# Seventeen fields looked up instead of eighteen, and block 2 turned two tiles later

**Profile.** How to read it: one execution, slowest core, us unless ns; L and a number is a source line. 1 busy time by engine, 2 the same in 40 slices (tenths; PEclk the granted TensorE clock), 3 DMA queues, 4 the chain that set the end, 5 groups by cost and what they waited for, 6 DMA issues and landing times.

```text
span 486.1 us, 6620 instructions
## 1 busy us (share of the span) xinstructions
PE 478.7 (98%) x2610; PEld 454.2 (93%) x2612; DVE 351.2 (72%) x357; ACT 215.4 (44%) x207; POOL 116.0 (24%) x102
## 2 busy tenths in 40 slices
PE   8999999999999999999999999999999999999997
PEld 5899999999999989999899999999999999999873
DVE  6788887758778865964858867768778785672665
ACT  5874544334444434344535335254434424341564
POOL 6777888778810000000000000000000000000230
PEclk9999999999999999999999999999999999999999
DMA  8367878446684571429789886423954552310000
GB/s 207 90 199 243 292 207 291 112 140 197 196 220 158 179 235 53 157 76 310 233 290 342 213 234 192 146 80 137 271 185 165 179 171 89 115 65 1 1 1 0
DMA packets 35690, 81.07 MB, mean 167 GB/s; under 512 B 6050, under 2 KB 9644, under 8 KB 35565
## 3 DMA queue, kind: packets, MB, share of 16 engines
q1 hardware_dynamic: 29361, 73.28, 48.1%
q10 hardware_dynamic: 3616, 6.75, 3.9%
q0 software_dynamic: 2688, 0.69, 1.3%
HBM read 70.41 MB, written 6.62 MB: 158 GB/s over the span
## 4 chain that ended last, share of the span: by engine, by line
PE 83%; DVE 8%; ACT 3%; DMA 2%; issue 1%; SPq 1%; ACTq 0%; DVEq 0%
PE looked L1131 12%; PE looked L1132 12%; PE looked L1133 12%; PE distance L1133 12%; PE distance L1131 12%; PE distance L1132 12%; PE looked L1099 2%; PE looked L1224 2%; DMA opB<-blocks 2%; DVE feat_lo L971 1%; PE distance L1224 1%; DVE feat L893 1%; PE tail L1105 1%; DVE feat L851 1%; DVE halves L812 1%
## 5 line engine op out<-in xcount | busy, mean ns | idle before, releaser
L701 ACT ACTIVATE w_hi<-w_raw 128x1600 fp32r<-128x1600 f32 (+2 forms) x48 | 67.0, 1395 | 161.1 <-PE distance L1133 149.7
L966 DVE TENSOR_TENSOR w_lo<-w_raw,w_hi 128x1600 fp32r<-128x1600 f32 (+4 forms) x61 | 79.7, 1325 | 79.5 <-ACT w_hi L701 79.5
L1131 PE MATMUL looked<-w_hi,feat_hi 128*128 128x400 f32 (+1 forms) x364 | 127.4, 350 | 1.8 <-DVE feat_lo L971 1.5
L1132 PE MATMUL looked<-w_lo,feat_hi 128*128 128x400 f32 (+1 forms) x364 | 125.5, 345 | 0.0
L1133 PE MATMUL looked<-w_hi,feat_lo 128*128 128x400 f32 (+1 forms) x364 | 125.3, 344 | 0.0
L1133 PE MATMUL distance<-w_hi,feat_lo 128*128 128x400 f32 (+1 forms) x364 | 125.2, 344 | 0.0
L1131 PE MATMUL distance<-w_hi,feat_hi 128*128 128x400 f32 (+1 forms) x364 | 125.1, 344 | 0.0
L1132 PE MATMUL distance<-w_lo,feat_hi 128*128 128x400 f32 (+1 forms) x364 | 124.6, 342 | 0.0
L550 POOL DMA_INDIRECT rows_b<-in_emb,table_row x84 | 106.2, 1265 | 25.6 <-issue 25.3
L971 DVE TENSOR_TENSOR feat_lo<-feat,feat_hi 128x2048 fp32r<-128x2048 f32 (+4 forms) x61 | 99.8, 1653 | 1.4 <-ACT feat_hi L703 1.4
L558 POOL TENSOR_TENSOR feat_lo<-feat,feat_hi 100x512 fp32r<-100x512 f32 x6 | 7.8, 1293 | 329.3 <-ACT feat L733 329.3
(11 more groups left out here) (150 smaller groups left out, 297.3 us busy)
## 6 DMA issues: line engine op xcount, KB each, us to landing
w_raw<-in_w SPq DMA_DIRECT2D x30, 800.0 KB, 4.9
w_raw<-in_w SPq DMA_DIRECT2D x20, 600.0 KB, 3.9
opB<-blocks SPq DMA_DIRECT2D x29, 256.0 KB, 4.5
opC<-blocks SPq DMA_DIRECT2D x7, 768.0 KB, 5.9
opB<-blocks SPq DMA_DIRECT2D x7, 512.0 KB, 7.2
blocks<-emb_t ACTq DMA_DIRECT2D x6, 512.0 KB, 3.8
opB<-blocks SPq DMA_DIRECT2D x2, 1024.0 KB, 9.0
blocks<-proj_t ACTq DMA_DIRECT2D x7, 256.0 KB, 5.3
```

Source lines behind the costliest of these rows:

```text
L701: act.activation(w_hi[0:R, s, 0:T, :], w_raw[0:R, s, 0:T, :], ACT.Copy).then_inc(w_hi_ready, 1)
L966: last = dve.tensor_tensor(w_lo[0:R, s, a:b, :], w_raw[0:R, s, a:b, :], w_hi[0:R, s, a:b, :].bitcast(fp32), ALU.subtract)
L1131: pe.matmul(out, hi, w_hi[0:R, s, q, :], start=start, stop=False)
L1132: pe.matmul(out, hi, w_lo[0:R, s, q, :], start=False, stop=False)
```

**Timings so far.**

| what | value |
|---|---|
| median of 3 runs | 487.52 us |
| the profiled execution's own time | 487.93 us |
| its span | 486.1 us |
| TensorE (PE) busy | 478.7 us, 98% |
| VectorE (DVE) busy | 351.2 us, 72% |
| ScalarE (ACT) busy | 215.4 us, 44% |
| GpSimd (POOL) busy | 116.0 us, 24% |
| indirect gathers, 84 of them | 106.2 us on GpSimd, mean 1265 ns |
| look-up matmuls into `looked`, 128 of them | 16.9 us, mean 275 ns |

**Task.**

```python
xe = emb[x + OFFSETS[None, :]]                       # (512, 39, 16)
z = jnp.max(xe, axis=2)
a = relu(relu(z @ sen_w1.T + sen_b1) @ sen_w2.T + sen_b2)
x_sen = a[:, :, None] * xe
def _bilinear_all(v, W):                             # all 741 pairs of fields
    proj = jnp.einsum('bfe,de->bfd', v, W)
    p = proj[:, I_IDX] * v[:, J_IDX]
    return p.reshape(v.shape[0], -1)
h = jnp.concatenate([_bilinear_all(xe, Wb1), _bilinear_all(x_sen, Wb2)], axis=1)   # (512, 23712)
for w, b, g, be in layers:                           # 400 outputs each
    h = relu(_bn(h @ w.T + b, g, be))                # statistics over the batch
return h @ mw3.T + mb3                               # (512, 1)
```

**Modification.** Seventeen fields are looked up and 22 gathered. The last group of look-ups holds one field. ScalarE makes the high part of part (0, 0) ahead of the last field's one-hot, and VectorE makes the product of that part ahead of collection 6. The weights of step 1 are split in high and low on VectorE, between collections 3 and 5, where ScalarE made the high part before. TensorE turns block 2 after part (2, 0) instead of after (1, 2), and projects it after (2, 1). ScalarE's order around `turn(0, 2)` stays.

```diff
-PICKED = 18
+PICKED = 17
-GROUPS = [(a, a + GROUP) for a in range(0, PICKED, GROUP)]
+GROUPS = [(a, min(a + GROUP, PICKED)) for a in range(0, PICKED, GROUP)]
@@ scalar
             for f in range(PICKED):
+                if f == PICKED - 1:
+                    early_step(0, 0)
                 act.wait_ge(distance_ready, f + 1)
...
-            early_step(0, 0)
             copy_lower(7)
             early_step(0, 1)
-            weights_high(1)
             turn(0, 1)
@@ vector
             collect(3)
             weights_low(0)
+            weights_high(1)
             collect(4)
+            weights_low(1)
             collect(5)
-            collect(6)
             early_product(0, 0)
             early_low(0, 0)
+            collect(6)
             early_product(0, 1)
             collect(7)
             early_low(0, 1)
             early_product(0, 2)
             early_product(1, 0)
             early_low(0, 2)
-            weights_low(1)
             early_low(1, 0)
@@ tensor
             early_multiply(1, 2)
-            turn(0, 2)
             early_multiply(1, 3)
             early_multiply(2, 0)
+            turn(0, 2)
+            early_multiply(2, 1)
             project(0, 2)
-            early_multiply(2, 1)
             early_multiply(2, 2)
```

**Estimate beforehand.** The prediction took TensorE, busy 98% of the span, to bound the kernel. Gaps of 2.4 and 0.9 us, less 0.2 kept of the look-up, made 3.1 us more: 490.6 us, range 489.0 to 492.2.

**Outcome.** The edit cost 0.72% of the run time.

The changed kernel takes 491.46 us (median of four runs, 490.91 to 491.57) against 487.48 us before (now four runs), a ratio of 1.0072 with a 95% interval of 1.006 to 1.0084: 4.0 us slower. The profiled execution took 491.36 us with a span of 489.5 us, against 487.93 and 486.1 before.

A forecast was written before the change was run, and what follows sets the result against it.

The forecast's parts named there:

- The gap at the turn: At block 2's new turn: TensorE idles through copy 0.60, store issue 0.44, high part 0.64 and low part 0.69, 2.4 us.
- 0.9 us more ahead of the next two-tile part: Behind step 2's second tile: product, wait and low part take 3.5 us against some 2.6 us of matmuls and projection.
- Only 0.2 us kept of the look-up: At the front: of about 1.1 us for the removed field, 0.2 stays; first block product starts near 29 us, as before.
- The product of the first tile: At the front: ran at 26.85 us, could run only slightly earlier, waiting for transferred rows issued from about 22 us on.
- the collection in front of it on VectorE: Ahead of the second part: the extra collection takes back what VectorE saves on step 1's weights.
- The gathers land before the later turn: On GpSimd: the four more gathers should land before block 2's later turn; no time was added for them.
- The sum: Whole kernel: 2.4 + 0.9 us added, less 0.2 kept of the look-up, is 3.1 us slower.
- The other side: Strongest opposing case: early product saves the whole field, later ScalarE and VectorE slack swallows the turn's gap, 486.5 us.

**Why the prediction was right in the main and short by a fifth.**

The main cause: block 2 is turned two tiles later, so its copy on ScalarE, which comes ahead of the high part of the next tile, part (2, 1), in ScalarE's order, comes 5 us later too, and no TensorE work is left to cover copy, store issue, high part and low part. That wait was 2.56 us in the profile of the change. With the turn and the projection moved alone, in the kernel before, it was 2.55 us, and that kernel took 491.99 us against 488.14 us (+3.85, some of it at a clock that had fallen behind the wait); the whole change took 491.46 against 487.48 (+3.98). With the copy put behind (2, 1)'s high part and nothing else altered, the changed kernel took 489.23 us against 488.14 (+1.1): about 3 of the 4 us are ScalarE's order.

- *The gap at the turn, forecast at 2.4 us: a copy, its store's issue, a high part and a low part in a row.* Right: 2.56 us, the rest being short pauses between engines. The rows of one copy, one issue, one high part and one low part were enough, because the order of ScalarE could be read from the program. The Trainium skill, PSUM — Partial Sum Buffer, section "Engine vs sequencer instructions", says that ScalarE's, VectorE's and GpSimd's queues are strict first in, first out. The trace agrees: the product was ready at 46.92 us, and its high part started at 50.63, behind the copy.
- *0.9 us more ahead of the next two-tile part.* Right: part (2, 2) starts 3.48 us after (2, 1) (52.04 to 55.52), where before a tile and the projection took 2.62 (46.46 to 49.08). The two gaps together, forecast at 3.3 us, are the 3.28 us that TensorE takes longer over the same matmuls, from part (1, 2) to part (3, 0).
- *Only 0.2 us kept of the look-up, because the last one-hot comes late and the first block product starts as before.* The size was about right, and this reason wrong. From the first distance product to the first block product it was 23.06 us before (6.01 to 29.07) and 22.24 us after (6.87 to 29.11), so 0.82 us was kept there; the same clock times only came about because the warm-up ran 0.94 us longer in that profile. The product of the first tile, which the forecast let start only slightly earlier, came 1.49 us earlier by this count (20.84 and 19.35), right behind VectorE's collection and without a wait for rows. The next part gave it back, at 25.66 us before (31.67) and 25.60 after (32.47): the collection in front of it on VectorE, which the forecast did name, is what takes it. Up to part (1, 2) 0.16 us is kept (35.61 and 35.45). The new front is thus worth next to nothing, and costs nothing.
- *The gathers land before the later turn.* Right for the changed kernel: TensorE goes on from 48.87 into the turn at 48.88. It is close, though. With the turn and the projection back at their old places the changed kernel waited 3.74 us ahead of the turn, for the gathers, and took 492.41 us against 488.14, so the later turn was needed for 22 gathered fields, and it only swapped one wait for another.
- *The sum, 3.1 us.* Measured 4.0: the sum is where the forecast fell short. Its own terms came out at 3.1 in the profile, 3.28 us more from part (1, 2) to part (3, 0) and 0.16 kept ahead of that. It stopped ahead of step 4, the first step behind the hand-made ones, which comes 0.28 us later still (its wait is 0.90 us for 0.62). The two profiles are 3.43 us apart: 0.86 us lie before the first distance product, behind a longer warm-up whose matmuls the change does not touch, and 0.83 come back behind step 4, 0.64 of them a wait near 238 us that is gone. The half microsecond from there to the 4.0 of the medians is of the size by which the kernel before differs between two series of its own runs (487.48 and 488.14 us), and no run settles it.
- *The other side: the early product saves the field, and slack swallows the gap.* There was too little slack. With the first chain opened fully (ScalarE's copy behind the high parts of both (2, 1) and (2, 2)), the changed kernel still took 492.35 us against 488.39. Step 4 started 1.60 us late, by block 2's rows from memory, which come late by the same turn, and its first tile took 3.75 us instead of 2.24, since the clock fell behind the wait.

**What to carry to other kernels.**

When work moves on one engine, read the programs of the engines that receive it: an instruction that stays where it was in an in-order queue now waits longer, and everything behind it waits too, however ready it is. Price the move by the first ready instruction behind the moved one, then look for the second reader (here SyncE's queue and the rows for step 4) before calling the chain mended. The Trainium skill, Perfetto Trace Analysis, section "Optimization Strategy", advises looking for the gaps on the bounding engine and the semaphore that ends each; here that names VectorE's low part, and only the engine two steps back shows that the order on ScalarE was the cause.

**What was not expected of the hardware.**

A single idle of TensorE of 2.3 to 3.7 us was followed in the profiles of three kernels by matmuls at half rate: spacing 0.33 us for 0.18, granted clock 0.50 where it was 1.00 (1.2 for 2.4 GHz), for some 3 us, after waits of 2.55 us (the turn moved alone), 3.74 (the changed kernel with the turn at its old place) and 2.35 (with ScalarE's copy behind both high parts). In the profile of the change a wait of 2.56 us left the clock at 1.00. The Trainium skill, TensorE: Matmul & The Clock Gate, section "What's actually happening", says the throttled clock is the default and activity releases it. The half-rate stretches after an idle agree with that. The two waits of 2.55 and 2.56 us with different outcomes show that the length of the idle alone does not decide it here. Of the timed runs of the change the one with a mean clock below 1 (0.997) was the fastest, 490.91 us, so the fallen clock is not what made the change slow. In the three other kernels it is part of the time.

The warm-up at the start varied too: 14 matmuls took 4.89 us before and 5.83 after, 5.99, 5.71 and 4.70 us in the three kernels that share the change's front, and 4.62 in the one with the turn moved alone, which has the old front. Their weight loads stand 0.43 us apart up to 4.59 us before and up to 6.30 us after, and closer behind that before; the profile gives a granted clock of 1.00 for both, so the cause is not shown. With it the first distance product stands at 5.77 to 7.03 us, so that the start of everything moves by up to 1.3 us from run to run.

Two gathers on GpSimd took 2.22 and 2.31 us where most took 0.94, at 19.58 and 23.36 us after the change, beside the two weight operations that VectorE now does there (20.70 to 21.69 and 23.04 to 24.86 us). The first of them starts under step 0's subtraction of the weights (19.38 to 20.78), which the kernel before has too, beside a gather of 0.94 us:

```profile
19.58 2.22 POOL L550 DMA_INDIRECT rows_b<-in_emb,table_row  x1 [0.30 <-issue]
...
23.36 2.31 POOL L550 DMA_INDIRECT rows_b<-in_emb,table_row  x1 [0.30 <-issue]
```

Before, the long ones among the first 28 were 2.45 us at 7.07 and 2.03 us at 34.39, the second beside the subtraction for step 1 at 33.79. The two gathers that start under that subtraction, one in each trace, end 0.81 us after it: at 25.67 us against 24.86 after the change, at 36.42 against 35.61 before. The 28th gather starts at 45.10 us after and at 41.86 before, with as many ahead of it; the two long ones take 2.65 us more than two of 0.94. The splitting of the weights on VectorE at its new place may thus itself have made block 2's rows later. No run separated it, and it stays open.
